# Two-layer LSTM with three interleaved unit groups: where ScalarE and VectorE finish group Z inside a step

**Profiler page.** The page is one execution under the profiler, slowest core; times in us unless marked ns, Lnnn a source line. Parts: engine busy times, 40 slices in busy tenths (PEclk is TensorE's granted clock), DMA queues, the critical chain, the costliest instruction groups (busy, mean ns, idle before and its releaser), DMA issues. The chain is left out here.

```text
span 1425.9 us, 77990 instructions; the slowest of 8 cores (1419.6 to 1425.9 us)
## 1 busy us (share of the span) xinstructions
PE 1229.6 (86%) x32023; PEld 1181.5 (83%) x32023; DVE 1157.9 (81%) x6218; ACT 969.3 (68%) x4679; POOL 121.2 (8%) x356
## 2 busy tenths in 40 slices
PE   4477766478888899989999999999568999999998
PEld 3377656477777899979999999999467999999997
DVE  6488865489866788878888888888679999999998
ACT  4488855466644566646665666665379999999997
POOL 5244300000000000000000000000010111111100
PEclk9799986799999999999999999999789999999999
DMA  8300000233300000000000000000022000000000
GB/s 165 71 7 7 6 2 2 63 91 94 99 18 4 4 5 5 5 4 5 5 5 5 5 5 5 5 5 5 6 79 74 6 6 6 3 6 6 5 3 6
DMA packets 36862, 32.30 MB, mean 23 GB/s; under 512 B 3145, under 2 KB 31255, under 8 KB 36445
## 3 DMA queue, kind: packets, MB, share of 16 engines
q1 hardware_dynamic: 36494, 27.18, 7.7%
HBM read 26.22 MB, written 0.95 MB: 19 GB/s over the span
## 5 line engine op out<-in xcount | busy, mean ns | idle before, releaser
L1472 ACT ACTIVATE hid<-pH,b1c 128x115 f32<-128x115 f32 x1024 | 272.8, 363 | 14.8 <-PE pH L1400 10.9
L796 PE MATMUL zX<-hist,u 128*128 128x64 f16 x5376 | 239.4, 194 | 46.9 <-DVE hist L1004 40.1
L796 PEld LDWEIGHTS zX<-hist,u 128*128 128x128 f16 x5376 | 192.4, 98 | 56.6 <-DVE hist L1004 49.2
L796 PE MATMUL zY<-hist,u 128*128 128x64 f16 x5376 | 233.8, 194 | 0.0
L796 PEld LDWEIGHTS zY<-hist,u 128*128 128x128 f16 x5376 | 190.5, 99 | 0.4
L1649 DVE TENSOR_TENSOR hidp<-hid,hidp 128x460 f16<-128x460 f32 x256 | 161.2, 630 | 8.8 <-ACT hidp L1477 7.5
L907 ACT ACTIVATE fioX<-zX 128x128 f32<-128x128 f32 x230 | 63.9, 278 | 148.1 <-PE zX L796 148.1
L796 PE MATMUL zZ<-hist,w 128*128 128x64 f16 x3720 | 148.3, 193 | 1.5 <-issue 1.5
L796 PEld LDWEIGHTS zZ<-hist,w 128*128 128x128 f16 x3720 | 133.0, 98 | 1.8 <-issue 1.5
L1412 PE MATMUL pO<-room,hidp 128*115 128x128 f16 x1728 | 122.5, 220 | 10.5 <-DVE moe L1659 10.5
L796 PE MATMUL zX<-XN,w 128*128 128x64 f16 x2772 | 121.2, 195 | 9.1 <-issue 9.1
(11 more groups left out here) (229 smaller groups left out, 3291.5 us busy)
## 6 DMA issues: line engine op xcount, KB each, us to landing
stage<-in_L_ffn_W SPq DMA_DIRECT2D x32, 512.0 KB, 4.4
own<-x SPq DMA_DIRECT2D x115, 4.0 KB
room<-in_rows SPq DMA_DIRECT2D x2, 800.0 KB
room<-in_rows SPq DMA_DIRECT2D x4, 384.0 KB
stage<-in_L_attn_W SPq DMA_DIRECT2D x2, 512.0 KB, 7.3
stage<-in_L_attn_U SPq DMA_DIRECT2D x1, 1024.0 KB, 10.9
room<-in_patches SPq DMA_DIRECT2D x1, 612.5 KB
room<-in_rows SPq DMA_DIRECT2D x4, 128.0 KB
```

Source lines behind the costliest of these rows:

```text
L796: return pe.matmul(out, weights, moving, start=start, stop=stop, skip_group_check=True)
L1472: ins = nc.scalar.activation(hid[:, n % DEPTH, c, :], pH[n % DEPTH][:, c * TT:(c + 1) * TT], ACT.Relu, bias=b1c[:, n, c:c + 1])
```

**Old kernel.**

| | us |
|---|---|
| Time, median of 3 runs (lowest to highest) | 1429.13 (1426.89 to 1429.14) |
| Profiled execution, its time | 1427.69 |
| Profiled execution, span of the slowest core (core 4) | 1425.9 |
| TensorE busy over the span | 1229.6 (86%) |
| VectorE busy over the span | 1157.9 (81%) |
| ScalarE busy over the span | 969.3 (68%) |
| First 40 steps with Z, then 115 steps with Z | about 500 to 1005 of the span |

**Task.**

```python
def step(carry, inp):            # layer 0: H = 256; layer 1: H = 128
    h, c = carry
    z = z_in + h @ U             # z_in = x @ W + b
    i, f, g, o = jnp.split(z, 4, axis=-1)
    i = sigmoid(i); f = sigmoid(f); g = tanh(g); o = sigmoid(o)
    c_new = f * c + i * g
    h_new = o * jnp.tanh(c_new)
    ...
x = _lstm_layer(inputs, mask, W0, U0, b0)
latent = _lstm_layer(x, mask, W1, U1, b1)
...
h = h + _L0_attn_ref(_layernorm(h), ...)
h = h + _L0_ffn_ref(_layernorm(h), ...)
```

**Change tried.** On ScalarE, tanh of Z's state of the previous step is issued behind the first three gates of Y instead of between those of X and those of Y. On VectorE, the high half of Z's output is made behind f*c and i*g of Y (and the cell of X) instead of behind f*c and i*g of X. The instructions themselves stay as they are.

```diff
@@ ScalarE, one step @@
                     if j is not None:
                         gates(X, j)
+                        gates(Y, j)
                     if t is not None and t > az:
                         tanh(Z, t - 1)
                     if j is not None:
-                        gates(Y, j)
                         out_gate(X, j)
                         out_gate(Y, j)
                         tanh(X, j)
@@ VectorE, one step @@
                     if j is not None:
                         forget(X, j)
                         admit(X, j)
-                    if behind:
-                        high(Z, t - 1)
-                    if j is not None:
                         if j >= exact:
                             cell(X, j)
                         forget(Y, j)
                         admit(Y, j)
                         if j < exact:
                             cell(X, j)
                         keep_o(X, j)
+                    if behind:
+                        high(Z, t - 1)
                     if behind:
                         whole(Z, t - 1)
                     if j is not None:
```

**Effect.** Change in run time: +0.33%.

The kernel with the change takes 1433.73 us against 1428.80 us for the kernel before, medians of 12 runs each; the ratio is 1.0033 with a 95% interval of 1.0021 to 1.0045, so it is slower, by 4.9 us in the medians. The profiled execution took 1434.42 us, with a span of 1432.6 us on its slowest core, core 6.

What follows compares the result with a forecast made beforehand. The prediction took TensorE as the limit in steps with Z, with slack ahead of each consumer. Its sum was 0 us for each of 155 steps with Z, others untouched: 1428.6 us, range 1425.8 to 1431.8 us.

Steps and rivals of the forecast that it cites:

- TensorE is the limit in these steps, busy for 50.00 of 50 us, and isn't waiting: Steps with Z: TensorE at 29.4 ns a product, 3.3 us a step, waiting for VectorE only 0.2 us from 700 to 980.
- TensorE takes Z's low half eight products after it starts on Z's recurrent products, so 0.16 us are left over even with a slip of 0.19 us: Z's low half: there at 802.20, or 802.39 with the slip, taken at about 802.55; 0.13 to 0.16 us stays over.
- the sum's term of 0 us for each step with Z: Whole forecast: 0 us for each of the 155 steps with Z, as each consumer has more slack than its data's slip.
- The gates of Y can hardly start earlier: ScalarE: gates of Y can hardly use tanh of Z's 0.19 us place, as Y's last products are issued only just before.
- What follows on ScalarE may slip by up to 0.19 us: ScalarE work behind the gates of Y, tanh of X's state above all, may start up to 0.19 us later.
- X's high half and Z's own high half have slack: X's there at 802.34, or 802.53 with slip, taken at 802.66; Z's moves some 0.4 us, still ahead of 802.31.
- On VectorE, Z's high half leaves a gap that the cell of X spends waiting anyway: VectorE: Z's high half leaves a gap the cell of X spends waiting anyway, and comes after i*g of Y.
- The strongest way to the other side: ScalarE and VectorE slips, about 0.4 us together, overrun Z's low half's slack by some 0.06 us in 155 steps: about 1438 us.

**Why the prediction was wrong.**

The measured outcome, 1.0033 times the time before, has one main cause: in each step with Z, TensorE waits for Z's low half (what the float16 high half leaves out of Z's output) before its first recurrent product of Z, and VectorE now makes Z's high half between i*g of Y and that low half. The low half comes 0.069 us later (1.191 to 1.260 us after the first product of X's next input), the gap in TensorE goes from 0.069 to 0.137 us, and the step from 3.304 to 3.371 us. With TensorE's wait for the low half moved behind the eight products that don't need it, the gap was 0.029 us and the step 3.267 us with the change and without it.

Point by point:

- **TensorE is the limit in these steps, busy for 50.00 of 50 us, and isn't waiting.** This step failed. It read busy time. A product is recorded as 0.19 us long, but the products start 0.029 us apart, so six or seven overlap, and a gap of less than 0.19 us between starts leaves no idle time. In the kernel before the gap of 0.069 us held 0.040 us of waiting in the median step. Moving the wait alone made that kernel faster, 0.9962 times its time (0.9951 to 0.9974). Weight loads hide nearly as much: each is recorded as 0.098 us long, and they were busy for 49.97 of 50 us before and 49.42 after. What shows the wait is the count of products in a full-clock stretch: 1,699 before, 1,664 after, 1,721 with the later wait.
- **TensorE takes Z's low half eight products after it starts on Z's recurrent products, so 0.16 us are left over even with a slip of 0.19 us.** This step failed, and it decided the outcome. The code waits for both halves first:

```python
project(Z, t, plain)
wait(high_ready[Z], t - az)
wait(low_ready[Z], t - az)
recur(Z, t, Z, 0, True)      # eight products of the high half
recur(Z, t, Z, 1, True)      # four of the low half
```

  The slack was counted at the place where the data are used and not at the place where they are waited for. One VectorE instruction of the same form, added to the kernel before just ahead of Z's whole value, made the low half 0.137 us later and the step 0.132 us longer, 1.0134 times the time (1.0119 to 1.0148): no slack at all. So the sum's term of 0 us for each step with Z is what was mis-sized; it measured 0.067 us. The sum also let the data be there when the instruction that makes them ends; in the kernel before 0.147 us pass from the recorded end of the low half (1.410 us) to the first product behind the wait (1.557 us).
- **The gates of Y can hardly start earlier.** Right: they start 0.201 us after the same product in both kernels. So the tanh in front of them didn't hold them up.
- **What follows on ScalarE may slip by up to 0.19 us.** Right as a bound and harmless: tanh of X's state starts at 0.833 instead of 0.766 us. With the VectorE half of the change alone it starts at 0.698 us, and the step was 3.368 us against 3.371 with both. Beside the VectorE half the ScalarE half thus costs and gives nothing. By itself it took 1.044 times the time of the kernel before, because VectorE then stands for the later tanh of Z's state with all else queued behind it.
- **X's high half and Z's own high half have slack.** Right. X's ends at 1.615 us, 0.070 later than before, and TensorE takes it at 1.971 us. Z's starts 0.48 us later and ends at 1.073 us, well ahead of 1.625 us, where the recurrent products of Z start.
- **On VectorE, Z's high half leaves a gap that the cell of X spends waiting anyway.** Half right. The cell of X does wait, for i*g of X, but starts at 0.440 instead of 0.514 us, and f*c of Y 0.067 us earlier. The high half costs a place of 0.135 us further on. The difference, 0.068 us, is the lateness of the low half, and so of the step.
- **The strongest way to the other side: the low half overruns its slack by 0.06 us in each of 155 steps, 1438 us.** It named the right item, and that its size per step is near the 0.067 us measured is luck: it came from slips of 0.4 us against a slack, while the slip is 0.069 us and there was no slack.

From the step to the whole: about 153 steps by 0.067 us make 10.3 us, but 6.1 us are found in the trace and 4.9 us between the medians. The trace of the kernel before has more interruptions, in which TensorE issues nothing while nothing that the profile shows holds it up. One of them in the kernel before:

```profile
774.45 0.19 PE L796 MATMUL zZ<-hist,w 128*128 128x64 f16 x1
775.35 0.31 PE L796 MATMUL zZ<-hist,w 128*128 128x64 f16 x5 [0.71 <-issue]
```

Spacings over 0.06 us elsewhere in a step than at the wait, less the usual 0.029, add up to 5.9 us per core before and 3.0 us after, which is 0.040 and 0.020 us for each step. An interruption ahead of the wait also makes TensorE late, so that the low half is already there: in the 80 steps before that have more than 0.06 us of it between the first product of X's next input and the wait, the median gap was 0.029 us instead of 0.070. So the mean gap rose by 0.063 us (0.075 to 0.138), a little less than the median one. The mean step rose by 0.043 us only, which is these 0.063 us less the 0.020, and 153 times that is 6.6 us. Why the interruptions come isn't known, and whether the change made them fewer isn't shown: they differ between executions as well, with 2.1 us per core in a second measurement of the change and 0.3 us with its VectorE half alone on another chip. Why the medians are 4.9 us apart and not 6.1 can't be read from one traced execution of each kernel; the two profiled executions themselves are 6.7 us apart.

The Trainium skill, Perfetto Trace Analysis, section "Tensor Engine Instruction (MATMUL, LD_WEIGHTS)", says that a matmul's reported end is an estimate, computed from the instruction's size and a delay of the on-chip memory. The traces fit that: from 700 to 980 us of the kernel before, all 1,007 recurrent products of Z are recorded at 0.189 to 0.203 us. Its section "Identifying the Most-Contended Engine" says that matmul busy time is a bad measure of how near TensorE is to its limit, and that weight-load busy time and the achieved rate are good ones. On matmul busy time the traces agree: 50.00 of 50 us at 1,664 and at 1,721 products. They agree for the achieved rate, as those counts show; weight-load busy time shows 49.97 of 50 us where the step still held 0.040 us of waiting, and there the measurement decides.

**What to carry to other kernels.**

Before an engine is called the limit, compare the starts of its instructions with the usual spacing, place by place in a step: waits shorter than an instruction's recorded length are in no idle time and in no list of waits. Slack is counted to the instruction that stands behind the wait in the code, which may be well ahead of the first one that uses the data. When an instruction moves within an in-order engine, what it costs is its place at the new spot less what the work in between can really use at the old one; here 0.135 less 0.067 us, and moving the wait on the other engine was worth more than either order.

**What the runs showed of the hardware.**

VectorE takes a new 128x64 instruction every 0.135 us though each is recorded as 0.219 us long, and one that needs the result of the instruction just before it starts 0.253 us after that one (i*g of X at 0.187, cell of X at 0.440). At its old spot Z's high half started at 0.372 us and the cell of X at 0.514 us; without it the cell of X still had to wait for i*g of X until 0.440 us. So the move gave only 0.074 us back there, and 0.067 us at f*c of Y. From the recorded end of Z's low half to the start of the TensorE product that waited for it 0.147 us pass (1.478 to 1.625 us). From ScalarE to VectorE it depends on the pair: 0.032 us from the recorded end of X's first gates to the start of f*c (0.012 to 0.044 us), but 0.102 us from the end of tanh of Z's state to Z's high half (0.270 to 0.372 us in the kernel before).
